# Token rows for the attention values loaded from a token-wise copy of the input, in place of transposes on TensorE

### What is the reference?

```python
def _ln_c(v, eps=1e-06):                      # over the channels of a token
    m = jnp.mean(v, axis=1, keepdims=True); s = jnp.var(v, axis=1, keepdims=True)
    return (v - m) / jnp.sqrt(s + eps)

def conv(x, Wq, bq, Wk, bk, Wv, bv, gamma):   # criss-cross attention, CQ = 32
    q = einsum('bchw,oc->bohw', x, Wq) + bq   # k, v alike; v has all 256 channels
    energy_H = einsum('bchw,bcjw->bhwj', q, k)
    energy_W = einsum('bchw,bchj->bhwj', q, k)
    att = softmax(concatenate([energy_H, energy_W], axis=-1), axis=-1)
    out_H = einsum('bcjw,bhwj->bchw', v, att[..., :48])
    out_W = einsum('bchj,bhwj->bchw', v, att[..., 48:])
    return gamma[0] * (out_H + out_W)

def ffn(x, expert_sel, keys, values):         # 32 experts, top 2, 64 hidden
    sel = sigmoid(xt @ expert_sel.T)
    sel_val, sel_idx = top_k(sel, 2)          # w: the two gates of a token, else 0
    h = relu(einsum('td,edh->teh', xt, keys))
    return einsum('teh,te,ehv->tv', h, w, values)

x = x + conv(_ln_c(x), ...)
t = tokens(x)
t = t + ffn(layernorm(t), ...)
```

### Which lines change?

The host passes `x_tok`, the input with the channels last, beside `x`. `xc` is gone, and `XT` is six tiles instead of two, four of them where `xc` was. SyncE loads the six column tiles of an image by DMA when the attention of the image before has ended. rstd is written to DRAM (one float apiece) and read back as `RL` in both orders of the tokens, also ahead of the next image's load. VectorE multiplies the column tiles by rstd between the maxima and the routing. In the column half ScalarE, after each store of a step to `Z`, requests the row tile of that step into the same `XT`, and multiplies it by rstd four steps later. TensorE's turns and ScalarE's copies of them are left out. The sums move from bank 6 to bank 5, and the wait for the ranks' use moves from ahead of the sums to ahead of the row half.

```diff
@@ -17,7 +17,7 @@
 PAGE = P
 
 
-def build(nc, x, Wq, bq, Wk, bk, Wv, bv, gamma, expert_sel, keys, values, out):
+def build(nc, x, x_tok, Wq, bq, Wk, bk, Wv, bv, gamma, expert_sel, keys, values, out):
     B, C, H, W = x.shape
     CQ = Wq.shape[0]
     E, _, HID = keys.shape
@@ -51,6 +51,9 @@
     assert H == W == 48 and C == 256 and CQ == 32 and HID == 64 and CT % P == 0 and TPB % 2 == 0
 
     x_d = x.rearrange("b (c p) h w -> b p c (h w)", p=P)
+    rows_d = x_tok.rearrange("b (n l a) w c -> b n (a w) l c", l=PAIRS, a=2)
+    cols_d = x_tok.rearrange("b h (n l a) c -> b n l a h c", l=PAIRS, a=2)
+    rstd_d = nc.dram_tensor("rstd_row", (NT,), F32, kind="Internal").ap()
     nmax_d = nc.dram_tensor("nmax_rows", (2, 2, NT), F32, kind="Internal").ap()
     rsum_d = nc.dram_tensor("rsum_row", (1, NT), F32, kind="Internal").ap()
     slots_d = nc.dram_tensor("slots_dram", (FILLS * TPB * PAGE, ROW), F32, kind="Internal").ap()
@@ -78,12 +81,15 @@
         owner_all = ctx.enter_context(nc.sbuf_tensor("owner_all", [P, NPAGE], F32))
 
 
-        X0, xn, xc = (three_at[:, k * XN:(k + 1) * XN].rearrange("p (c t) -> p c t", c=CH) for k in range(3))
+        X0, xn = (three_at[:, k * XN:(k + 1) * XN].rearrange("p (c t) -> p c t", c=CH) for k in range(2))
         X = [X0, sb("X1", [P, CH, NT])[:]]
 
         QK = [sb(f"QK{o}", [KX, 2 * NT], F32R) for o in range(2)]
         PT = [sb(f"PT{o}", [L, H // 2, L]) for o in range(2)]
-        XT = sb("XT", [L, 2, PAIRS, C])
+        last_two = sb("last_two", [L, 2, PAIRS, C])
+        first_four = three_at[0:L, 2 * XN:2 * XN + 4 * PAIRS * C].rearrange("p (n l c) -> p n l c", n=4, c=C)
+        XT = [first_four[:, n] for n in range(4)] + [last_two[:, n] for n in range(2)]
+        RL = sb("RL", [L, 2, H // 2])
         R = sb("R", [P, NT])
         Z = sb("Z", [P, CH, NT])
         x2t = sb("x2t", [P, TPB, ROW])
@@ -170,7 +176,6 @@
         rstd_ready = sem("rstd_ready")
         rstd_spread = sem("rstd_spread")
         normed = sem("normed")
-        xc_ready = sem("xc_ready")
         qk_done = sem("qk_done")
         qk_hi = sem("qk_hi")
         qk_ready = sem("qk_ready")
@@ -192,7 +197,9 @@
         rsum_ready = sem("rsum_ready")
         rsum_out = sem("rsum_out")
         rsum_in = sem("rsum_in")
-        xt_turned = [sem(f"xt_turned{o}") for o in range(2)]
+        xt_loaded = [sem(f"xt_loaded{n}") for n in range(NCH)]
+        rstd_out = sem("rstd_out")
+        rstd_in = sem("rstd_in")
         xt_ready = [sem(f"xt_ready{o}") for o in range(2)]
         z_part = [sem(f"z_part{o}") for o in range(2)]
         z_col = sem("z_col")
@@ -242,6 +249,7 @@
         VSTEPS = 3
         GSTEPS = 32
         THIRD = TPB // 3
+        LAG = 4
         SENT = 16 * THIRD * TOPK
 
         block = phase.enter_context(nc.Block())
@@ -277,7 +285,26 @@
                     sp.dma_start(QK[o][KQ:KX, k * NT:(k + 1) * NT].bitcast(F32), Z[0:4, 0, :]).then_inc(aug_placed, 16)
                 sp.wait_ge(aug_placed, 32 * k + 32)
 
+            def load_columns(i, n):
+                for a in range(2):
+                    d = cols_d[bass.ds(i, 1), n, :, a].rearrange("o l h c -> (o h) l c")
+                    sp.dma_start(XT[n][a * H:(a + 1) * H], d).then_inc(xt_loaded[n], 16)
+
             def front(i, p, both):
+                if both:
+                    sp.wait_ge(z_part[1], i * NJ)
+                    sp.sem_inc(sp_passed, 1)
+                for n in range(NCH):
+                    load_columns(i, n)
+                sp.wait_ge(rstd_ready, i + 1)
+                sp.sem_inc(sp_passed, 1)
+                sp.dma_start(rstd_d.rearrange("(t p) -> p t", p=P), sv[0][:, 3, :], allow_slow_non_contiguous=True).then_inc(rstd_out, 16)
+                sp.wait_ge(rstd_out, i * 16 + 16)
+                sp.sem_inc(sp_passed, 1)
+                sp.dma_start(RL[:, 1], rstd_d.rearrange("(r p) -> p r", p=L), allow_slow_non_contiguous=True).then_inc(rstd_in, 16)
+                by_w = rstd_d.rearrange("(h r a) -> a h r", h=H, a=2)
+                for a in range(2):
+                    sp.dma_start(RL[a * H:(a + 1) * H, 0], by_w[a], allow_slow_non_contiguous=True).then_inc(rstd_in, 16)
                 if not (isinstance(i, int) and i == B - 1):
                     if both:
                         sp.wait_ge(logits_ready, i * 3)
@@ -374,6 +401,8 @@
 
             def front(i, p, both):
                 pool.wait_ge(var_ready, i + 1)
+                if both:
+                    pool.wait_ge(rstd_out, i * 16)
                 nc.gpsimd.tensor_tensor(sv[0][:, 3, :], sv[0][:, 2, :], mhalf[:], ALU.pow).then_inc(rstd_ready, 1)
                 if not both:
                     prefill()
@@ -568,59 +597,38 @@
                                                 QK[o][0:KX, t:t + L], start=True, stop=True)
                     last.then_inc(shifted, 1)
 
-                def turn(o, n):
-
-                    for h in range(2):
-                        k = 2 * n + h
-                        if k >= 2:
-                            pe.wait_ge(xt_ready[o], i * NJ + k - 1)
-                        elif o == 1:
-                            pe.wait_ge(xt_ready[0], i * NJ + NJ)
-                        for l in range(2):
-                            t = (2 * k + l) * L
-                            for c in range(CH):
-                                last = nc.tensor.transpose(bank[4 + k % 2][0:L, (l * CH + c) * P:(l * CH + c + 1) * P],
-                                                           (xc, xn)[o][:, c, t:t + L], ident[:])
-                        last.then_inc(xt_turned[o], 1)
-
                 def attend(o, n):
 
-                    pe.wait_ge(xt_ready[o], i * NJ + 2 * n + 2)
+                    pe.wait_ge(xt_ready[o], i * NCH + n + 1)
                     for c in range(CH):
                         k = 2 * n + c
                         if k >= 4:
                             pe.wait_ge((z_col, z_sum)[o], i * NJ + k - 3)
                         for l in range(PAIRS):
-                            last = nc.tensor.matmul(bank[k % 4][:, l * L:(l + 1) * L], XT[:, n % 2, l, c * P:(c + 1) * P],
+                            last = nc.tensor.matmul(bank[k % 4][:, l * L:(l + 1) * L], XT[n][:, l, c * P:(c + 1) * P],
                                                     PT[o][:, n * PAIRS + l, :], start=True, stop=True)
                         last.then_inc(z_part[o], 1)
 
-                pe.wait_ge(xc_ready, i + 1)
-                turn(0, 0)
                 if both:
                     rank(i - 1)
-                turn(0, 1)
-                if both:
-                    pe.wait_ge(rank_used, i)
 
                 for o in range(2):
                     pe.wait_ge(exp_done, i * NJ + (o + 1) * NCH)
                     for l in range(H):
-                        last = nc.tensor.matmul(bank[6][0:H, (1 + o) * P:(1 + o) * P + W], pick[:, H - 1 - l:2 * H - 1 - l],
+                        last = nc.tensor.matmul(bank[5][0:H, (1 + o) * P:(1 + o) * P + W], pick[:, H - 1 - l:2 * H - 1 - l],
                                                 PT[o][:, l // 2, (l % 2) * W:(l % 2 + 1) * W], start=(l == 0), stop=(l == H - 1))
                     last.then_inc(sums_ready, 1)
                 for o in range(2):
                     if o == 1:
                         pe.wait_ge(z_col, i * NJ + NJ)
-                        turn(1, 0)
+                        if both:
+                            pe.wait_ge(rank_used, i)
                     for n in range(NCH):
-                        if n + 1 < NCH and (o, n) != (0, 0):
-                            turn(o, n + 1)
                         attend(o, n)
                         if o == 0 and n == 0:
 
                             pe.wait_ge(sums_kept, i + 1)
-                            nc.tensor.transpose(bank[6][:, 0:P], SC[:], ident[:]).then_inc(sums_turned, 1)
+                            nc.tensor.transpose(bank[5][:, 0:P], SC[:], ident[:]).then_inc(sums_turned, 1)
             def back(i, p):
                 project(i, p)
                 pe.wait_ge(sums_added, i + 1)
@@ -678,10 +686,6 @@
                     if both and n == 2:
                         sigmoid(i - 1)
 
-                for c in range(CH):
-                    last = nc.scalar.copy(xc[:, c, :].rearrange("p (w h) -> p w h", w=W),
-                                          xn[:, c, :].rearrange("p (h w) -> p w h", h=H))
-                last.then_inc(xc_ready, 1)
                 for k in range(NJ):
                     o, n = divmod(k, NCH)
                     act.wait_ge(shifted, i * NJ + k + 1)
@@ -689,17 +693,14 @@
                                          bank[k % 4][0:L, 0:CT].rearrange("p (r t) -> p r t", t=L),
                                          ACT.Exp).then_inc(exp_done, 1)
 
-                def keep(o, n):
-
-                    if n >= 2:
-                        act.wait_ge(z_part[o], i * NJ + 2 * n - 2)
-                    elif o == 1:
```

(50 more changed lines are left out.)

### What did one profiled run look like?

One profiled execution on the slowest core, in us unless ns is written; L12 is line 12 of the kernel. 1 busy time (PEld: TensorE's weight loads), 2 busy tenths in 40 slices (PEclk: granted clock), 3 DMA queues, 4 the chain that ended last, 5 costly groups with the idle time before them and its releaser, 6 DMA issues. The chain is left out here.

```text
span 1592.5 us, 28072 instructions
## 1 busy us (share of the span) xinstructions
PE 1250.9 (79%) x9604; PEld 1091.9 (69%) x9605; DVE 876.6 (55%) x2584; ACT 649.9 (41%) x1299; POOL 682.9 (43%) x674
## 2 busy tenths in 40 slices
PE   3479789879869969969978978790299788898880
PEld 3377678678659759749758767660299787887880
DVE  4505864864765664873774586554155455555461
ACT  0442544444355165155254254310155454554440
POOL 5010107207306404603601710715377777777773
PEclk9679979969969969978987987985599999999995
DMA  4996103103203112112211300622477899999986
GB/s 169 424 379 277 60 10 131 74 3 128 83 4 113 42 62 88 65 62 71 82 60 41 114 1 14 181 66 74 171 229 226 325 323 340 360 358 369 350 311 239
DMA packets 67264, 257.86 MB, mean 162 GB/s; under 512 B 15296, under 2 KB 19744, under 8 KB 61728
## 3 DMA queue, kind: packets, MB, share of 16 engines
q1 hardware_dynamic: 28464, 114.04, 21.1%
q0 software_dynamic: 31776, 123.45, 20.0%
q10 hardware_dynamic: 6912, 18.88, 3.0%
HBM read 113.51 MB, written 142.66 MB: 161 GB/s over the span
## 5 line engine op out<-in xcount | busy, mean ns | idle before, releaser
L359 POOL DMA_INDIRECT slots_dram<-x2t,slot x288 | 285.1, 990 | 550.1 <-DVE slot L875 464.7
L1131 POOL DMA_INDIRECT y_dram<-ybuf,y_to x320 | 320.4, 1001 | 118.9 <-issue 62.8
L1167 PE MATMUL bank<-three_at,hT 128*128 x640 | 170.0, 389 | 41.4 <-DVE ybuf L1264 41.3
L1264 DVE SCALAR_TENSOR_TENSOR ybuf<-bank,weight,pages_in 128x256 f32<-128x256 f32 x320 | 144.2, 480 | 73.9 <-PE bank L1167 73.9
L594 PE MATMUL bank<-PT,XT 96*128 96x96 f32 x1536 | 183.4, 274 | 0.1
L594 PEld LDWEIGHTS bank<-PT,XT 96*128 96x128 f32 x1536 | 177.8, 192 | 0.8 <-issue 0.3
L1157 PEld LDWEIGHTS bank<-xT,key 128*128 128x128 f32 x1280 | 170.7, 194 | 8.6 <-ACT xT L1196 0.2
L1157 PE MATMUL bank<-xT,key 128*128 128x128 f32 x1280 | 171.4, 278 | 0.0
L1167 PEld LDWEIGHTS bank<-three_at,hT 128*128 128x128 f32 x640 | 109.5, 193 | 58.0 <-issue 48.1
L701 ACT COPY XT<-bank 96x512 f32<-96x512 f32 x192 | 104.3, 589 | 91.0 <-PE bank L582 90.8
L433 PE MATMUL bank<-Z,wvT 128*128 128x384 f32 x384 | 134.7, 500 | 8.4 <-DVE X L785 6.9
(11 more groups left out here) (176 smaller groups left out, 2108.3 us busy)
## 6 DMA issues: line engine op xcount, KB each, us to landing
slots_dram<-x2t POOLq DMA_DIRECT2D x18, 2340.0 KB, 29.8
pages_in<-slots_dram SPq DMA_DIRECT2D x80, 520.0 KB, 5.5
y_in<-y_dram SPq DMA_DIRECT2D x48, 768.0 KB, 7.2
out_dram<-o_out ACTq DMA_DIRECT2D x48, 384.0 KB, 7.7
three_at<-in_x SPq DMA_DIRECT2D x4, 2304.0 KB, 9.0
X<-in_x SPq DMA_DIRECT2D x4, 2304.0 KB, 8.4
R<-rsum_row SPq DMA_DIRECT2D x8, 1152.0 KB, 6.8
y_dram<-ybuf,y_to POOLq DMA_INDIRECT x320, 5.1
```

What stands on the lines that cost most here:

```text
L359: nc.gpsimd.indirect_dma_start(out=slots_d, out_offset=bass.IndirectOffsetOnAxis(ap=slot[:, t, k:k + 1], axis=0), in_=x2t[:, t, :], in_off ...
L1131: nc.gpsimd.indirect_dma_start(out=y_d, out_offset=bass.IndirectOffsetOnAxis(ap=y_to[:, u % UN:u % UN + 1], axis=0), in_=ybuf[:, u % UN, : ...
L1167: nc.tensor.matmul(bank[4 + (2 * k + h) % 4][:, 0:C], hT[:, k % XP, h, :], vals_sb[:, bass.ds(es[h], 1), :], start=True, stop=True).then_i ...
L1264: stt(ybuf[:, u % UN, :], bank[4 + u % 4][:, 0:C], weight[:, r, u % PG:u % PG + 1], pages_in[:, r, u % PG, 0:C], ALU.mult, ALU.add).then_i ...
```

### What were the times without the change?

| what | before |
|---|---|
| median of 3 runs | 1592.27 us (1586.76 to 1597.13) |
| the profiled execution: its time, its span | 1594.26 us, 1592.5 us |
| mean granted TensorE clock | 0.874 |
| busy: PE, PEld, DVE, ACT, POOL | 1250.9, 1091.9, 876.6, 649.9, 682.9 us |
| attend (L594): first start in the first image, in the sixth; last start of all | 109.4, 738.5; 1020.4 us |
| second block, from about | 1141 us |
| turning matmuls of the values (L582) | 768, 108.2 us busy |
| ScalarE: XT copies (L701); column-wise copy (L682), one image | 192, 104.3 us; 8.17 us |
| VectorE: a 128x384 add (L989); a 128x768 multiply (L981) | 0.55 us; 0.95 us |
| an image's load (2304 KB), issue to landing | 8.4 to 9.0 us |
| load of the keys, pieces of 256 B | 11.0 us |

### What happened to the run time?

Slower: a run takes 3.1% more time than it did.

The changed kernel took 1644.93 us (median of 3 runs, 1633.28 to 1645.80) against 1592.27: 1.031 times as long, 95% interval 1.022 to 1.040. It is slower by about 53 us; 1560 was forecast. The profiled execution has a span of 1642.9 us.

A forecast was written before the change was run, and what follows sets the result against it. The prediction took a period of 125.8 us per image to bound the kernel, with GpSimd's row stores capping the gain; 1592 - 38 (images 1 to 6) - 8 (image 7) + 14 (start) = 1560 us, range 1535 to 1592.

The forecast's parts named there:

- 38 us won in six middle images: Images 1 to 6, first block: about 6.3 us won in each, 38 in all, because GpSimd's row stores limit the gain.
- 8 in the last: Image 7, the last of the first block: about 8 us won.
- 14 lost at the start: First image: the token copy that needs the prefill waits until about 177 us, some 14 us later than before.
- The column half goes from 15.3 to 13.5 us: Attend steps, column half: ScalarE's two copies to Z (1.71 us) plus a tile request end last; 15.3 us becomes about 13.5.
- The row half goes from 18 to about 13 us: Attend steps, row half: without turns, VectorE's work of about 2.1 us a step ends last; 18 us becomes about 13.
- Six multiplications of 1.25 us on VectorE leave the ranks where they were: Ahead of the gate: six tile multiplications, about 1.25 us each, offset the 3 us of turns removed; 1 to 2 us won.
- GpSimd's 46 us of row stores cap the gain at 6.3 us an image: GpSimd idles only 6.07 us before the next rstd, slots come at most 1 us earlier: about 6.3 us won per image.
- The prefill starts nearly 30 us later, ends near 177 us and costs 14 us: First image: 8 us write, 12 reads, 9 load delay the prefill nearly 30 us; token copy waits until about 177, 14 later.
- The danger is in the 4-byte transfers, at 50 us more prefill and 4 us an image: rstd's transfers take two or three times longer: prefill 50 us late, maxima held 4 us per image, about 1625 us; slower 0.11.

### Why was the prediction wrong?

The prediction was 1560 us: 38 us won in six middle images, 8 in the last, 14 lost at the start. Measured were 1644.9 us against 1592.3. The first image's attention ended 39.6 us later than before, and the seven images behind it lost another 10.5 us where 46 were to be won.

**The main cause of the missing gain is TensorE's clock in the row half.** The change takes the turns out of the row half and also lets TensorE idle 2.17 us ahead of it, since ScalarE now scales a tile before its last column store. In each row half from the second image to the eighth TensorE then runs slow: the granted clock was 1.00 ahead of the stretch and 0.50 to 0.55 over the row half (nearly all of it at the 1.2 GHz level), and 16 attend matmuls take 3.5 us instead of 1.9. Filling that stretch with ten useless transposes, and changing nothing else, left 1.08 us of it, kept the clock at 1.00 in these seven images, brought the sixth image's row half from 19.3 to 11.4 us and the kernel from 1644.9 to 1599.7 us: 45 of the 53 us by the medians, 38 between the two profiled executions. The reverse was seen too: in the kernel before, with its turns, an idle stretch lengthened from 0.89 to 2.26 us by two idle copies on ScalarE took the clock down in all eight images, and the kernel took 1616.6 us in one execution instead of 1590.8. The Trainium skill, TensorE: Matmul & The Clock Gate, section "What's actually happening", puts it as "the default state is throttled, and activity releases the throttle"; the trace agrees that the clock follows activity, but it also shows TensorE busy for all 19.30 of 19.30 us at 0.54, so being busy did not bring the clock back here.

**The main cause of the loss is the first image.** Its attention ended at 181.1 us instead of 141.5. Three row tiles were requested while the second half of GpSimd's prefill (18 transfers of 2340 KB, 43 MB in all) stood in the DMA queues, and landed 17 us apart. A tile is 384 rows of 1 KB, 24 for each of 16 DMA engines; 17 us / 24 = 0.71 us a row. While the prefill ran with little beside it in the kernel before (60 to 80 us) the engines moved 424 GB/s, 26.5 GB/s each; in 0.71 us that is 18.8 KB, about one partition's piece of the prefill (18,720 bytes). So the numbers fit one row behind each piece. With that piece cut to 2,080 bytes five tiles requested beside the prefill came 7.5 to 1 us apart, and with the prefill's second half held back, on top of the extra transposes, all were in by 130.0 us and the attention ended at 139.5 us. The alternation with another queue's piece is what the Trainium skill, DMA: Bandwidth & Descriptors, section "Queues, rings and completion order", describes: each DMA engine goes round-robin between the queues that have work, switching at packet boundaries. The traces agree, by 0.7 us a row beside large pieces and 7.5 us or less a tile beside small ones.

Step by step:

- *The column half goes from 15.3 to 13.5 us.* Right: 13.2 us.
- *The row half goes from 18 to about 13 us.* Wrong: this is the step that failed. Before, it took 16.4 us to the start of the projection, not 18, and after, 19.3. The durations were taken at full clock, and the forecast did not ask how long TensorE would wait with the new order on ScalarE, nor what its clock would be behind that wait. With the clock held the sixth image's took 11.4 us.
- *Six multiplications of 1.25 us on VectorE leave the ranks where they were.* Right: 1.2 us each, and the ranks start 1.7 us after the shifted scores, 1.5 before.
- *GpSimd's 46 us of row stores cap the gain at 6.3 us an image.* The mechanism is right but it was not reached: GpSimd idled 43.9 us in all ahead of six rstds. With the clock held this fell to 1.7 us, and the period to 122.4 us, 3.4 below that of before. The gain under the cap was mis-sized, 3.4 instead of 6.3. The slots were to come 1 us earlier behind the rstd; in the third to seventh images they came 74.3 us behind it in the mean with the clock held, 72.2 before, and the stores took 47.4 us instead of 46.4.
- *The prefill starts nearly 30 us later, ends near 177 us and costs 14 us.* It started 25.8 us later, at 60.9 us, and its last transfer landed at 177.2. But it was not what the token copies waited for: they began at 203.9 us, behind the attention. The cost of 14 us is the second step that failed: the 39.6 us by which the first attention ended late came from the row tiles beside the prefill, which the forecast left out. Only the order of starts was costed, not what the new transfers meet.
- *The danger is in the 4-byte transfers, at 50 us more prefill and 4 us an image.* Not what happened. In the first image the write took 14 us, behind the column tiles in its queue, and a read 4 us, 3.4 in the median of all images. But with the second image's load put first, so that the prefill started at 36.8 us, the write lasted 63 us and the reads about 50, and the kernel took 1672.9 us.

The two causes act on different images, the late tiles on the first and the clock on the seven behind it. With the clock held the kernel was still 40 us above the forecast. The first image accounts for 24 of them (38.3 us late instead of 14) and the smaller gain in six middle images for 17 (3.4 us each instead of 6.3).

What stays open: how much of the first image's 40 us could be had at all. Putting the second image's load first made the kernel slower (1672.9 us), and cutting the prefill into pieces of 2,080 bytes changed nothing (1643.9 us). Holding the prefill's second half, on top of the extra transposes, ended the first attention 40 us earlier, but left 14.5 us of it one image later and no clear gain in the time (1597.5 us against 1599.7). Nor is it settled why, with the stretch filled to 1.08 us, the clock fell in the fifth image of one of two profiled executions. And no run took the scaling of the first row tile off ScalarE, which would shorten the wait without extra work on TensorE; VectorE idled 9.1 us ahead of its first addition in the sixth image.

### What carries over to other kernels?

When work is taken off TensorE, look at what it waits for next, and price the stretch behind that wait at both clock levels: a wait that grew from 0.9 to 2.2 us cost 8 us behind it (a row half of 19.3 us instead of 11.4), and 10 useless matmuls won that back. Before small transfers are added, look up in the trace what large transfer runs at that time and in what pieces: a 1 KB piece can cost the time of the other queue's whole piece. And a long side transfer that was just hidden (before, the prefill's last transfer landed at 148.2 us, 14 us ahead of the token copies) is on the path as soon as anything is put ahead of it.

### What did the runs show of the hardware?

- In the kernel after, an idle stretch of TensorE of 2.17 us took the granted clock from 1.00 to a mean of 0.50 to 0.55 over the row half behind it in all seven images from the second on. With the stretch filled up to 1.08 us it fell behind it in one of 14 images (two executions), and in two more behind a further wait of 1.42 or 2.27 us in the row half.
- In the kernel before, with turns behind the stretch, 0.89 us never took it down there, 1.39 us did for 3 to 4 us in seven of eight images, and 2.26 us did in all eight, for 3 to 10 us.
- Back-to-back float32 attends, with TensorE busy for 19.3 us on end, did not bring it back. With 128x128 turns between them it came back 3 to 10 us behind the stretch. In the kernel after it came back 2 to 5 us into the 128x384 projection (sixth image: 0.51 over the first 2.6 us, 1.00 over the next 21).
- Beside a prefill in 18,720-byte pieces a write of 9 KB in 4-byte pieces lasted 63 us, as against 14 us with no prefill beside it; 2.4 MB of column tiles stood ahead of it in both. A 384 KB tile in 1 KB rows took 17 us beside that prefill, one of 192 KB about 9 us.
